# Attention operands through DRAM: block layout per tile, keys first for the last head tiles, and other places for some early and late work

**Trace summary.** One profiled execution on the slowest core, in us unless ns is written; L12 is line 12 of the kernel. 1 busy time (PEld: TensorE's weight loads), 2 busy tenths in 40 slices (PEclk: granted clock), 3 DMA queues, 4 the chain that ended last, 5 costly groups with the idle time before them and its releaser, 6 DMA issues.

```text
span 464.0 us, 6630 instructions
## 1 busy us (share of the span) xinstructions
PE 382.6 (82%) x2191; PEld 156.5 (34%) x2191; DVE 298.5 (64%) x1031; ACT 302.1 (65%) x372; POOL 69.9 (15%) x157
## 2 busy tenths in 40 slices
PE   0368568559699999999999999999999999996753
PEld 0234234323132433323333333333333333332432
DVE  5899999873537466464755655665556655566795
ACT  1121122146579889898898989898998989983120
POOL 5012322331020211202211110010100101000100
PEclk9985875757879999999999999999999999998587
DMA  5000033343620311213121120000000010000000
GB/s 171 0 1 0 2 114 113 108 137 92 161 74 23 92 40 54 61 31 90 35 58 53 42 73 21 1 0 2 1 1 1 0 47 6 1 6 8 6 6 17
DMA packets 37424, 20.28 MB, mean 44 GB/s; under 512 B 3403, under 2 KB 36491, under 8 KB 37387
## 3 DMA queue, kind: packets, MB, share of 16 engines
q1 hardware_dynamic: 36811, 19.43, 14.3%
q10 hardware_dynamic: 576, 0.39, 0.3%
HBM read 10.37 MB, written 9.44 MB: 43 GB/s over the span
## 4 chain that ended last, share of the span: by engine, by line
PE 54%; ACT 15%; DVE 13%; SPq 8%; issue 4%; DMA 4%; POOL 1%; DVEq 0%; ACTq 0%; POOLq 0%
PE ps L1113 19%; ACT prob L935 14%; PE ps L1095 13%; SPq L458 5%; PE ps L344 4%; PE ps L301 4%; PE ps L298 4%; DMA parts_dram<-partsT 3%; PE ps L333 2%; PE ps L379 2%; PE ps L1121 2%; DVE bscale L231 1%; PE ps L471 1%; SPq L447 1%; DMA X<-x 1%
## 5 line engine op out<-in xcount | busy, mean ns | idle before, releaser
L935 ACT ACTIVATE prob<-ps,minus_bound 128x1024 f32<-128x1024 f32 x256 | 269.1, 1115 | 43.6 <-PE ps L1095 42.0
L1113 PE MATMUL ps<-prob,Vop 128*32 128x512 f32 x1024 | 139.9, 619 | 0.8 <-issue 0.8
L1095 PE MATMUL ps<-Qop,Kop 32*128 32x512 f32 x512 | 101.0, 509 | 17.9 <-ACT prob L935 12.0
L1095 PEld LDWEIGHTS ps<-Qop,Kop 32*128 32x128 f32 x512 | 41.9, 186 | 146.4 <-ACT prob L935 118.6
L350 DVE SCALAR_TENSOR_TENSOR X<-ps,X 128x128 f32<-128x128 f32 x32 | 9.3, 290 | 51.7 <-PE ps L344 51.5
L344 PE MATMUL ps<-wdT,hT 128*128 128x128 f32 (+1 forms) x192 | 33.9, 320 | 6.4 <-ACT hT L215 6.4
L284 POOL TENSOR_TENSOR rstd<-moments,eps 128x1 f32<-128x1 f32 x48 | 9.2, 191 | 190.9 <-DVE moments L479 126.6
L298 PE MATMUL ps<-wguT,xT 128*128 128x352 f32 x64 | 32.2, 590 | 3.9 <-ACT xT L215 3.8
L215 ACT COPY xT<-ps 128x128 f32<-128x128 f32 x21 | 5.6, 267 | 45.0 <-PE ps L371 27.2
L1113 PEld LDWEIGHTS ps<-prob,Vop 128*32 128x32 f32 x1024 | 20.4, 109 | 40.5 <-issue 36.0
L344 PEld LDWEIGHTS ps<-wdT,hT 128*128 128x128 f32 (+1 forms) x192 | 28.1, 220 | 13.0 <-ACT hT L215 10.4
(11 more groups left out here) (93 smaller groups left out, 460.5 us busy)
## 6 DMA issues: line engine op xcount, KB each, us to landing
parts_dram<-partsT SPq DMA_DIRECT2D x48, 128.0 KB, 1.9
Kop<-parts_dram SPq DMA_DIRECT2D x64, 64.0 KB, 2.2
Qop<-parts_dram SPq DMA_DIRECT2D x48, 64.0 KB, 2.3
parts_dram<-partsT SPq DMA_DIRECT2D x32, 64.0 KB, 1.7
X<-x SPq DMA_DIRECT2D x2, 512.0 KB, 6.0
Qop<-parts_dram SPq DMA_DIRECT2D x4, 256.0 KB, 5.0
out<-X SPq DMA_DIRECT2D x1, 512.0 KB, 2.9
out<-X SPq DMA_DIRECT2D x8, 64.0 KB, 1.6
```

Source lines behind the costliest of these rows:

```text
L935: a.activation(prob[:, step % SLOTS, 2 * pr:2 * pr + 2, :], ps[pr][:, :, :], ACT.Exp, bias=minus_bound[:, 0:1], scale=SM_SCALE).then_inc(p ...
L1095: last = pe.matmul(ps[pr][:, q, :], Kop[r0:r0 + ROWS, b, k, st * P:(st + 1) * P], Qop[r0:r0 + ROWS, b, k, half * QC:(half + 1) * QC], star ...
L1113: last = pe.matmul(ps[2][32 * j:32 * j + 32, u % 2, :], Vop[u % 2][:, st, j, :], prob[:, step % SLOTS, j, :], start=(st == 0), stop=(st == ...
```

**Starting point.**

- median of 3 runs: 466.08 us (465.81 to 467.97)
- the profiled execution's own time: 465.86 us
- its span in the profile: 464.0 us
- TensorE busy: 382.6 us, 82%
- ScalarE busy: 302.1 us, 65%
- VectorE busy: 298.5 us, 64%
- granted TensorE clock, 105 to 110, 110 to 120, 120 to 125, 125 to 130 us: 0.56, 1.00, 0.80, 0.50
- stores to DRAM, 64 or 128 KB each: 80, median 1.7 and 1.9 us to landing
- loads of keys, 64 KB each: 64, median 2.2 us to landing

**Computes.**

```python
def ffn(x, w_gate, w_up, w_down):            # fp4_linear: both operands blockwise FP4
    h = silu(fp4_linear(x, w_gate)) * fp4_linear(x, w_up)
    return fp4_linear(h, w_down)

def attn(x, W_q, W_k, W_v, W_o):
    q, k, v = heads(x @ W_q.T), heads(x @ W_k.T), heads(x @ W_v.T)
    q, k = rope(q), rope(k)
    weights = softmax(einsum('bhld,bshd->bhls', q, k) / sqrt(8))
    return einsum('bhls,bshd->blhd', weights, v).reshape(B, L, 128) @ W_o.T

x = x + 0.5 * ffn(layernorm(x), w_gate, w_up, w_down)
x = x + attn(layernorm(x), W_q, W_k, W_v, W_o)
x = x + 0.5 * ffn(layernorm(x), w_gate, w_up, w_down)
```

**Modification.** The internal DRAM tensor is laid out by tile, so that a load reads 2 KB pieces in place of 512-byte ones, and a head's group is its number modulo 4 (the weights are permuted on the host to match). A tile's parts are written by four stores (two for keys, two for queries) in place of five, with semaphores of their own for keys and queries. For tiles 4 to 7 of batch 0 all key stores and loads are issued first, and the queries' follow. The exponential has no bias; the values and the ones beside them are scaled by 2^-40 instead. The last head tile's projection and last transpose are put behind the scores of steps 0 and 2, the side work of units 0, 1 and 2 starts 3, 2 and 1 steps later, the first four tiles' values are prepared on their own, and the late output projections go to other phases.

```diff
-        parts_dram = nc.dram_tensor("parts_dram", [B, 2 * ROWS * H, L], F32, kind="Internal").ap()
+        parts_dram = nc.dram_tensor("parts_dram", [B, NT, 2 * ROWS * G, NG * P], F32, kind="Internal").ap()
...
-        Kop = sb("Kop", [P, B, NG, L], F32R)
-        Qop = sb("Qop", [P, B, NG, L], F32R)
+        Kop = sb("Kop", [P, B, NT, NG, P], F32R)
+        Qop = sb("Qop", [P, B, NT, NG, P], F32R)
...
-            sp.dma_start(dst[:, 0, 0:2], partsT[:, r, 0]).then_inc(parts_stored[r], 16)
-            sp.dma_start(dst[:, 1, 0:2], partsT[:, r, 1]).then_inc(parts_stored[r], 16)
-            sp.dma_start(dst[:, 0, 2:4], partsT[:, r, 0]).then_inc(parts_stored[r], 16)
-            for k in range(2):
-                sp.dma_start(dst[:, 1, 3 - k], partsT[:, r, 1, k]).then_inc(parts_stored[r], 16)
-            sp.wait_ge(parts_stored[r], STORES * (i // RING + 1))
+            for j in range(2):
+                slots = slice(2 * j, 2 * j + 2) if qk else slice(j, 4, 2)
+                sp.dma_start(rows[slots].rearrange("x p n -> p x n"), partsT[:, r, qk]).then_inc(parts_stored[qk][r], 16)
...
+        LATER = [3, 2, 1] + [0] * (UNITS - 3)
...
+        def first_phases(e):
+            return [(u, n) for u, later in enumerate(LATER) for n in [e - 2 * (u * NT + later)] if 0 <= n < 2 * NT]
...
         def late_outputs(p):
-            i = p - (MIXED - 1)
+            i = p - (MIXED - 2)
...
             def one_tile(b, t):
-                d_store(sp, b, t)
-                load(sp, Kop, 1, b, cols, first_loaded[b] if t < QT else keys_loaded[b][t - QT])
-                if t < QT or b:
-                    load(sp, Qop, 0, b, cols, first_loaded[b] if t < QT else second_loaded[b])
+                d_store(sp, b, t, 1)
+                d_store(sp, b, t, 0)
+                stored(sp, b * NT + t, 1)
+                load(sp, Kop, 1, b, t, t + 1, first_loaded[b] if t < QT else keys_loaded[b][t - QT])
+                stored(sp, b * NT + t, 0)
+                load(sp, Qop, 0, b, t, t + 1, first_loaded[b] if t < QT else second_loaded[b])
...
-            for t in range(NT):
+            for t in range(QT):
                 one_tile(0, t)
-            load(sp, Qop, 0, 0, slice(QC, L), second_loaded[0])
+            d_store(sp, 0, QT, 1)
+            keys(QT)
+            d_store(sp, 0, QT + 1, 1)
+            d_store(sp, 0, QT + 2, 1)
+            keys(QT + 1)
+            d_store(sp, 0, QT + 3, 1)
+            keys(QT + 2)
+            keys(QT + 3)
+            for t in range(QT, NT):
+                d_store(sp, 0, t, 0)
+            for t in range(QT, NT):
+                stored(sp, t, 0)
+            load(sp, Qop, 0, 0, QT, NT, second_loaded[0])
...
+            first_v(0, QT).then_inc(vop_started, 1)
+            d_low(g, NT - 3)
+            d_low(g, NT - 2)
             d_squares(g, NT - 1, 1)
-            for t in range(NT - 3, NT):
-                d_low(g, t)
+            d_low(g, NT - 1)
...
             def last_of_head():
+                d_high(v, NT - 3)
+                d_high(v, NT - 2)
                 d_rope(v, 0, NT - 1, NT - 1, 1, ps[3][:, 1, :])
-                d_high(v, NT - 3)
...
                 a.activation(prob[:, step % SLOTS, 2 * pr:2 * pr + 2, :], ps[pr][:, :, :], ACT.Exp,
-                             bias=minus_bound[:, 0:1], scale=SM_SCALE).then_inc(probs_ready, 1)
+                             scale=SM_SCALE).then_inc(probs_ready, 1)
...
             def up(p):
                 pe.wait_ge(x_updated, p - F2)
-                for i in late_outputs(p):
-                    pe.wait_ge(moments_ready, F2 + i + 1)
                 a_up(pe, p, p % 2, b1)
...
+                for p in at_phase(2 * step, 8):
+                    for i in late_outputs(p):
+                        pe.wait_ge(gu_used, p + 1)
+                        w_transpose(pe, i, b1)
+                for p in at_phase(2 * step, 10):
+                    for i in late_outputs(p):
+                        w_project(pe, i, i % 2, b1[:, P:2 * P])
...
                     for pr in range(2):
                         scores(u, st, pr)
-                    if u < UNITS:
-                        beside_first(u, st)
-                    else:
+                    if step == 0:
+                        c_project(pe, NT - 1, 1, ps[3][:, 1, :])
+                    if step == 2:
+                        d_transpose(pe, NT - 1, 1, ps[3][:, 0, :])
+                    for w, n in first_phases(2 * step):
+                        beside_first(w, n // 2)
+                    if u >= UNITS:
                         beside_second(step)
-                    if step == 1:
-                        pe.wait_ge(qkT_ready, NT - 1)
```

More of the change, by code:

```diff
@@ L32 @@
 RING = 4
-PART = G * 16
-STORES = 5 * 16
+STORES = 16 * 2
+LOADS = 16 * G
 VG = G * DH
@@ L37 @@
 SM_SCALE = 1.0 / float(np.sqrt(DH))
-BOUND = 28.0
-NORM_LIMIT = (BOUND / SM_SCALE) ** 2
+BOUND_BITS = 40
+NORM_LIMIT = (BOUND_BITS * float(np.log(2.0)) / SM_SCALE) ** 2
 PRED = float(np.float32(1.0 - 2.0 ** -24))
@@ L106, in program @@
         eps = sb("eps", [P, 1])
-        one = sb("one", [P, 1])
-        minus_bound = sb("minus_bound", [P, 1])
+        bound = sb("bound", [P, 1])
         wt0 = sb("wt0", [P, FJ * D])
@@ L179, in program @@
         qkT_psum, qkT_ready = sem("qkT_psum"), sem("qkT_ready")
-        parts_stored = [sem(f"parts_stored{i}") for i in range(RING)]
+        parts_stored = [[sem(f"parts_stored{k}_{i}") for i in range(RING)] for k in range(2)]
         first_loaded = [sem(f"first_loaded{b}") for b in range(B)]
@@ L435, in d_copy, with d_store, stored, load @@
             if f >= RING:
-                a.wait_ge(parts_stored[r], STORES * (f // RING))
+                for qk in range(2):
+                    stored(a, f - RING, qk)
             a.copy(qkT[:, r, :, :].rearrange("p k n -> p (k n)"), bank[:, 0:2 * P]).then_inc(qkT_ready, 1)
[L439 to L445, removed]
+        def d_store(sp, b, t, qk):
+            i, r = b * NT + t, (b * NT + t) % RING
+            rows = parts_dram[b, t].rearrange("(q x e) (k n) -> q x (e k) n", q=2, x=4, k=NG)[qk]
             sp.wait_ge(low_ready, i + 1)
-            sp.dma_start(dst[:, 0, 0:2], partsT[:, r, 0]).then_inc(parts_stored[r], 16)
-            sp.dma_start(dst[:, 1, 0:2], partsT[:, r, 1]).then_inc(parts_stored[r], 16)
-            sp.dma_start(dst[:, 0, 2:4], partsT[:, r, 0]).then_inc(parts_stored[r], 16)
-            for k in range(2):
-                sp.dma_start(dst[:, 1, 3 - k], partsT[:, r, 1, k]).then_inc(parts_stored[r], 16)
-            sp.wait_ge(parts_stored[r], STORES * (i // RING + 1))
-        def load(sp, operand, qk, b, cols, sem):
-            view = parts_dram[b, qk * ROWS * H:(qk + 1) * ROWS * H, cols].rearrange("(r k m) n -> m r k n", k=NG, m=G)
+            for j in range(2):
+                slots = slice(2 * j, 2 * j + 2) if qk else slice(j, 4, 2)
+                sp.dma_start(rows[slots].rearrange("x p n -> p x n"), partsT[:, r, qk]).then_inc(parts_stored[qk][r], 16)
+        def stored(e, i, qk):
+            e.wait_ge(parts_stored[qk][i % RING], STORES * (i // RING + 1))
+        def load(sp, operand, qk, b, first, last, sem):
+            view = parts_dram[b, first:last].rearrange("t (q r m) c -> q m r t c", q=2, m=G)
             for m in range(G):
-                sp.dma_start(operand[32 * m:32 * m + ROWS, b, :, cols].bitcast(F32), view[m]).then_inc(sem, 16)
+                dst = operand[32 * m:32 * m + ROWS, b, first:last].rearrange("r t k n -> r t (k n)")
+                sp.dma_start(dst.bitcast(F32), view[qk, m]).then_inc(sem, 16)
         def w_transpose(pe, i, bank):
@@ L488, in program @@
         F2 = B * NT
-        CONSTS = 9
+        CONSTS = 8
         ATTN_FREE = 2
@@ L557, in by_heads, with keys @@
                         sp.wait_ge(head_split[b], h + 1)
-                        for k in range(2):
-                            dst = shift_dram[k, bass.ds(h + b * H, 1), :].rearrange("h (t p) -> p (h t)", p=P)
+                        for j in range(2):
+                            dst = shift_dram[j, bass.ds(h + b * H, 1), :].rearrange("h (t p) -> p (h t)", p=P)
                             with nc.allow_non_contiguous_dma("the rare way"):
-                                sp.dma_start(dst, row_split[:, k, :]).then_inc(head_stored[b], 16)
+                                sp.dma_start(dst, row_split[:, j, :]).then_inc(head_stored[b], 16)
                         sp.wait_ge(head_stored[b], h * 32 + 32)
-                        for k in range(2):
-                            sp.dma_start(q_stage[ROWS + k:ROWS + k + 1, :],
-                                         shift_dram[k, bass.ds(h + b * H, 1), :]).then_inc(head_shift[b], 16)
-            for t in range(NT):
-                one_tile(0, t)
-            load(sp, Qop, 0, 0, slice(QC, L), second_loaded[0])
+                        for j in range(2):
+                            sp.dma_start(q_stage[ROWS + j:ROWS + j + 1, :],
```

(103 more changed lines are left out.)

26 lines of the change are left out of this document (13 added, 13 removed).

**Predicted.** It took waiting for keys to bound the start of attention, and busy TensorE the steps from 135 us on. Stall 4.15, low clock 4 and earlier start 1, less 0.6, gave about 8.5 us: 457.5 us, range 453 to 462.5.

**After the run.** The edit saved 4.5% of the run time.

| | before | after |
|---|---|---|
| median | 465.94 us (4 runs) | 445.62 us (4 runs, 444.57 to 445.76) |
| ratio to before | | 0.9551, 95% interval 0.9519 to 0.9582 |
| the profiled execution's own time, its span | 465.86, 464.0 us | 445.50, 443.7 us |
| TensorE busy | 382.6 us | 370.3 us |
| ScalarE busy | 302.1 us | 280.1 us |

The kernel became 20.3 us faster, outside the range that was forecast. The starts of the first and the last exponential cut this in three. Attention begins 3.7 us earlier (99.3 - 95.6). From its first to its last exponential it takes 303.5 us in place of 320.2, 16.7 us less. What follows is the same (464.0 - 419.5 and 443.7 - 399.1, 44.5 and 44.6 us). Of the 16.7 us, 8.7 lie in the first 16 steps and 8.0 in the 112 that follow, where no transfer of batch 0 is waited for and the granted clock is 1.00 in both kernels.

What follows compares the result with a forecast made beforehand.

Steps and rivals of the forecast that it cites:

- the exponential's bias, called worth nothing: At the start of attention: the exponential without its bias is worth nothing, as ScalarE waits there for TensorE.
- TensorE is busy 272.90 of 285 us: From 135 us on: work moved there from the first three steps is paid in full; only under 1 us is lost.
- The stall for the last key tile: Scores of step 7 wait 4.15 us for the last keys; with these at 112 to 115 us, the wait goes.
- the low clock behind it: Granted clock 0.50 from 125 to 130 us, after the idle stretch; removing this slow stretch gives some 4 us.
- its own terms, 2.7, 1.3 and 0.7 us: Slow stretch behind the stall: three batches of values at 0.9 us, scores about 1.3 us, transposes 0.7 us.
- Keys first: Head tiles 4 to 7: two key stores per tile, query transfers behind; last key tile at 112 to 115 us.
- The earlier start: First scores go from 98.46 to about 95.5 us; about 2.2 us of work moves into the loop, leaving 1 us.
- Larger pieces in DRAM: At the start of attention: the larger and fewer pieces of each load are worth nothing on this path.
- The sum had 8.5: Whole kernel: 4.15 + 4 + 1 - 0.6, about 8.5 us saved, so 457.5 us.
- 9.15 for the start: Start of attention: the stall's 4.15 us, the slow stretch's 4 us and 1 us from earlier first scores.
- 0.6 was forecast: Later steps: work moved there is the same work; only what had filled idle time, under 1 us, is lost.
- The feared wait of 1 us in each of nine late tiles: Late outputs behind the gate-up products make TensorE wait; with low clock lasting, 467.5 us; slower given 0.04.

**Why the prediction missed: the exponential's bias, called worth nothing, gave half of the result.**

**The main cause.** The largest single part of the 20.3 us is the exponential without its bias operand. Each of the 256 got 89 ns shorter (1115 to 1026 ns). Taken alone from the kernel before, the bias gave 8.95 us (463.89 to 454.94 us, ratio 0.9802). Put back alone into the kernel after, it cost 10.2 us by the medians (445.62 to 455.78 us; 12 us by the ratios to before; in its profiled execution a part is a stretch of lower clock in the last steps). The Trainium skill states this price, in "ScalarE: Activation LUTs", section "What ACT_TABLE_LOAD costs": each `[128,1]` pointer operand adds about 93 ns to an ACTIVATE with immediates. The trace agrees, with 89 ns.

**The step that failed.** The prediction said that the exponential without its bias is worth nothing on this path, since ScalarE waits there for TensorE. The path looked at was only the start of attention; no term was written for the 120 steps behind it. For these the prediction read that TensorE is busy 272.90 of 285 us and took the engine as the bound. It is not the bound alone. TensorE and ScalarE hand two PSUM buffers to and fro in each step, so that an exponential's end releases the next pair of scores. In the steps where the chain of waits names ScalarE, it holds two exponentials, 2.13 us with a bias and 1.95 without. In others the wait is inside the group of the four scores: 0.78 us with a bias and 0.63 without, for four equal matmuls at the same clock.

The starts of the exponentials show it for the 104 steps from 16 to 119, where the granted clock is 1.00 in all four kernels:

| steps 16 to 119 | with the bias | without | difference |
|---|---|---|---|
| the kernel before, and it without its bias | 253.04 us | 244.38 us | 8.66 us |
| the kernel after, and it with a bias | 254.30 us | 245.35 us | 8.95 us |

The 208 exponentials of these steps became 18.5 us shorter, and nearly half of that reached the end. Read downwards, the table shows that everything else in the change made these steps 1.0 to 1.3 us longer: the later steps got faster by the bias alone.

**The stall for the last key tile: right in mechanism, too large in the clock.** The prediction put 4.15 us on the stall, which went, and 4 us on the low clock behind it (its own terms, 2.7, 1.3 and 0.7 us, add up to 4.7). The stores and their order alone, in the kernel before, took the stall and the low clock away and gave 4.6 us (interval 2.9 to 6.6), not 8. By the starts of the exponentials the stall's part went in full: from step 4 to step 8 it took 5.0 us less, the 4.15 us of the stall and 0.9 us of one slow batch of values. From step 8 to step 16 only 1.7 us more came back, so the clock was worth some 2.6 us and not 4. In that trace step 4 starts 1.1 us later than before, 0.7 of it already at the first exponential; why is open.

**Keys first: less than it was taken for.** The prediction named both fewer stores and the queries behind the keys. With the queries' stores put back before each tile's key loads, step 7, the first to need the last key tile, waited only 1.18 us, the clock stayed at 1.00, and the kernel took 446.17 us against 445.62. Fewer stores and shorter issues had already brought a tile from 6.9 us to 4.3 to 4.5.

**The earlier start: right in time, too small in worth.** First scores were forecast at about 95.5 us and came at 94.79. It was said that 1 us is left, since a projection and a transpose of 2.2 us move into the loop. With them put back ahead of the loop, and the side work at its old steps, the kernel took 448.07 us, 2.5 us more than after (3.6 by the ratios). In that kernel TensorE waits 1.44 us for a rotated tile and 1.11 us for the first exponential; after the change the moved work stands in these places, and so is partly free.

**A wait that the prediction left out.** In the kernel before, TensorE idles 0.83 us before the first values, until GpSimd has written their operand. This wait is also there with the new stores alone, and is gone after the change, also where the projection, the transpose and the side work are back at their old places. The edit that prepares the first four tiles' values on their own was not tried alone.

**Larger pieces in DRAM: the size of the pieces is worth nothing, as said.** With 512-byte pieces in place of 2 KB ones (and the last query tiles loaded one by one) the ratio to before was 0.9619 against 0.961. The new layout as a whole is another matter: the issue of a load took 0.42 us with it and 0.60 without, and what that is worth was not measured alone.

**The rest of the sum.** With the bias back, everything else in place, the kernel was 1.9% faster than before, 8.1 us by the medians and 8.8 by the ratio. The sum had 8.5. That it comes so near is partly luck. In the traces, step 16 starts 13.1 us earlier than before with the bias in both kernels, and 10.6 us earlier without it in both; the sum had 9.15 for the start. Against that, steps 16 to 119 take 1.0 to 1.3 us longer where 0.6 was forecast, and with the bias the last eight steps lose 1.6 us more, with a clock of 0.71 in part of them. The feared wait of 1 us in each of nine late tiles did not come: from 136 to 399 us the trace shows no wait of TensorE above 0.15 us for attention's output or its copy. The places of the late output projections were not tried alone.

**What to carry to other kernels.**

When two engines pass buffers to each other in every step, an instruction of the less busy one can have a price, even if the other is shown busy for 96% of the time. Multiply what a change takes from one instruction by its count, and do not call it zero; here nearly half of it came through. Look at the same short piece (here a group of scores) in steps with and without slack; if equal matmuls at the same granted clock take 0.5 us at one place and 0.7 at another, look for a wait between them. To judge the rest of a change, compare kernels that are equal in its largest term: seen at equal bias, the 8.0 us that the later steps gained turn into a loss of about 1 us. Read a diff for its smallest edits with the largest counts before its largest edits with the smallest.

**What the runs showed of the hardware.**

A bias given as a column of 128 values cost 89 to 90 ns in each exponential of 128x1024, whether it held zeros (1115 ns) or -28 (1115 ns); without it the mean was 1025 and 1026 ns.

The issue of a 64 KB load took 0.60 us (median) in the kernel before and in it with the new stores, and 0.42 to 0.43 us with the new layout, both with 2 KB and with 512-byte pieces. So the size of a piece isn't what sets it in these kernels; which property of the layout does wasn't tried.

An idle stretch of TensorE of 4.15 us was followed by a granted clock of 0.50 from 125 to 130 us. Behind one of 1.18 or 1.64 us the clock stayed at 1.00. The length of a single wait doesn't decide it: in the kernel after with the bias back, the clock was 0.71 from 400 to 405 us, and the longest waits shown in the 5 us before that are 0.20 and 0.50 us.
